# The first layer's products in six steps of 128 rows, twelve squares apart, and the pair sums one step later

## The edit

The seven steps become six of 128 rows each: 117 rows of products as before and 11 more. The products that made the step of 78 rows (39 squares and 39 neighbours) are made by VectorE into `near_sb`; 66 of them go by one DMA per chunk to the last 11 rows of the six stacks. The twelve squares that are left are computed once more on 32 rows for each quarter of a chunk and go through four matmuls on 32 rows (`left_over`), into columns of the `wide` banks that `pair_sums` leaves free. ScalarE copies these out (`keep_left`), and VectorE instead of ScalarE takes the finished chunk to `x1g_sb` while it adds them. The stacks have two full sets of slots in place of a ring of seven; `near_sb` and `left_sb` have one buffer. `pair_sums` and `left_over` stand behind the second step of a chunk, and the slots of other work are moved to fit six steps.

```diff
-TURNS = (13, 0, 26)
+TURNS = (0, 13, 26)
-PAIRED = [(0, 0), (0, 1), (0, 2), (0, 3), (1, 1), (1, 2), (1, 3)]
+PAIRED = [(0, 1), (0, 2), (0, 3), (1, 1), (1, 2), (1, 3)]
 STEPS = len(PAIRED)
 STACK = len(TURNS) * FIELDS
+EXTRA = 128 - STACK
+NEAR = 2 * FIELDS
+LEFT = NEAR - EXTRA * STEPS
-Z_RING = 7
+Z_SLOTS = 2 * STEPS
...
-SELECT_AT = [(2, 0), (2, 1), (2, 2), (2, 2)]
+SELECT_AT = [(2, 5)] * PARTS
-REPEAT_AT = [(2, 1), (2, 3)]
+REPEAT_AT = (3, 0)
 TURN_AT = [[(2, 1), (2, 2)], [(2, 3), (2, 4)]]
...
@@ SyncE, chunk(t, q) @@
                 for j in range(len(TURNS)):
                     if c or j == 2:
                         load_turned(sp, t, q, 0, j)
+                if c > 1:
+                    load_extra(c - 1)
                 for shift in SHIFTS[1:]:
                     if c or shift != FIRST_BY_ACT:
                         load_shifted(sp, t, q, shift)
...
+                if c == 0:
+                    load_extra(0)
+
+            def load_extra(c):
+
+                sp.wait_ge(near_ready, c + 1)
+                wait(sp, w0_done, STEPS * (c - 1))
+                slots = slice(c % 2 * STEPS, (c % 2 + 1) * STEPS)
+                sp.dma_start(z_sb[STACK:, slots, :],
+                             near_sb[LEFT:, :]).then_inc(extra_in[c % 2], 16)
...
@@ VectorE @@
+            def near_products(t, q):
+
+                c = CHUNKS * t + q
+                dve.wait_ge(a_in[q % 2][0], 16 * len(TURNS) * (c // 2 + 1))
+                if c:
+                    dve.wait_ge(extra_in[(c - 1) % 2], 16 * ((c - 1) // 2 + 1))
+                nc.vector.tensor_tensor(near_sb[:, :], rows_of_x(t, q, 0, NEAR), a_sb[0:NEAR, q % 2, 0, :], ALU.mult
+                                        ).then_inc(near_ready, 1)
+
+            def squares(t, q):
+
+                c = CHUNKS * t + q
+                wait(dve, left_done, c - 1)
+                for g in range(GROUPS):
+                    b0 = (q * GROUPS + g) * GROUP
+                    x = s_sb[0:PART, t % 2, b0:b0 + GROUP, :].rearrange("r b d -> r (b d)")
+                    nc.vector.tensor_tensor(squares_sb[g * PART:(g + 1) * PART, c % 2, :], x, x, ALU.mult
+                                            ).then_inc(squares_ready, 1)
+
+            def keep_x1g(c):
+
+                dve.wait_ge(w0_done, STEPS * (c + 1))
+                dve.wait_ge(left_ready, GROUPS * (c + 1))
+                wait(dve, g_done, c - 1)
+                nc.vector.tensor_tensor(x1g_sb[:, c % 2, :, :], acc[c % 2][:, :].rearrange("p (g n) -> p g n", g=GROUPS),
+                                        left_sb[:, :].rearrange("p (g n) -> p g n", g=GROUPS), ALU.add
+                                        ).then_inc(x1g_ready, 1)
+
             def product(t, q, s):
...
-                wait(dve, w0_done, STEPS * c + s - Z_RING + 1)
-                shifted = b_sb[:, q % 2, shift - 1, :] if shift else rows_of_x(t, q, 0, rows)
-                nc.vector.tensor_tensor(z_sb[0:rows, slot, :], shifted, a_sb[0:rows, q % 2, n, :],
-                                        ALU.mult).then_inc(z_ready, 1)
+                wait(dve, w0_done, STEPS * (c - 1))
+                nc.vector.tensor_tensor(z_sb[0:STACK, c % 2 * STEPS + s, :], b_sb[:, q % 2, shift - 1, :],
+                                        a_sb[:, q % 2, n, :], ALU.mult).then_inc(z_ready, 1)
...
@@ VectorE, chunk(t, q) @@
                 c = CHUNKS * t + q
+                near_products(t, q)
+                squares(t, q)
+                if c >= 2:
+                    keep_x1g(c - 2)
                 for s in range(STEPS):
                     product(t, q, s)
...
@@ ScalarE @@
-            def keep_x1g(c):
-
-                act.wait_ge(w0_done, STEPS * (c + 1))
-                wait(act, g_done, c - 1)
-                nc.scalar.copy(x1g_sb[:, c % 2, :, :], acc[c % 2][:, :].rearrange("p (g n) -> p g n", g=GROUPS)
-                               ).then_inc(x1g_ready, 1)
-
-            def keep_g(c):
-
-                act.wait_ge(g_done, c + 1)
-                for r in range(PARTS):
-                    nc.scalar.copy(kept_samples(c)[:, r], summed(r)).then_inc(g_ready, 1)
+            def keep_left(c, r):
+
+                nc.scalar.copy(left_sb[:, r * OUT:(r + 1) * OUT], wide[r][:, SUMS:SUMS + OUT]).then_inc(left_ready, 1)
+
+            def keep_sums(c, r0, r1):
+
+                act.wait_ge(left_done, c + 1)
+                wait(act, x1g_ready, c)
+                wait(act, g_done, c)
+                for r in range(r0, r1):
+                    if c:
+                        nc.scalar.copy(kept_samples(c - 1)[:, r], summed(r)).then_inc(g_ready, 1)
+                    keep_left(c, r)
...
@@ TensorE @@
+            def left_over(c):
+
+                t, q = divmod(c - 1, CHUNKS)
+                pe.wait_ge(squares_ready, GROUPS * (c + 1))
+                if c:
+                    pe.wait_ge(left_ready, PARTS * c)
+                    wait(pe, g_ready, PARTS * (c - 1))
...
+                for g in range(GROUPS):
+                    part = slice(g * PART, (g + 1) * PART)
+                    last = nc.tensor.matmul(wide[g][:, SUMS:SUMS + OUT], squares_sb[part, c % 2, :],
+                                            w0_sb[part, STEPS, :], start=True, stop=True)
+                last.then_inc(left_done, 1)
...
@@ TensorE, chunk(t, q) @@
                     weigh(c, s)
-                    if s == 0:
+                    if s == 1:
+                        left_over(c)
                         if c:
                             pair_sums(c - 1)
+                    if s == 0:
                         if q % 2 == 0:
                             turn_x(t, q)
```

More of the change, by code:

```diff
@@ L38 @@
 COLS = TILE * DIM // CHUNKS
-TURNS = (13, 0, 26)
+TURNS = (0, 13, 26)
 FORWARD = (0, 7)
 SHIFTS = (0, 1, 2, 3)
-PAIRED = [(0, 0), (0, 1), (0, 2), (0, 3), (1, 1), (1, 2), (1, 3)]
+PAIRED = [(0, 1), (0, 2), (0, 3), (1, 1), (1, 2), (1, 3)]
 STEPS = len(PAIRED)
 STACK = len(TURNS) * FIELDS
-ROWS = [STACK if shift else 2 * FIELDS for _, shift in PAIRED]
+EXTRA = 128 - STACK
+NEAR = 2 * FIELDS
+LEFT = NEAR - EXTRA * STEPS
 HEIGHT = STACK + max(SHIFTS)
@@ L53 @@
 EXT = FIELDS + 1
+SUMS = GROUPS * PAIR * EXT
 CTX, H1, H2 = 16, 512, 256
@@ L62 @@
 HOT = max(LOOKED_UP[2:])
-SUM_AT = {(1, 5): 4, (1, 6): 4, (2, 1): 4, (2, 2): 4, (2, 5): 4, (2, 6): 4,
-          (3, 1): 4, (3, 2): 4, (3, 3): 4, (3, 4): 3}
-H1_AT = [(3, 6), (0, 1)]
+SUM_AT = {(1, 4): 4, (1, 5): 4, (2, 1): 4, (2, 2): 4, (2, 4): 4, (2, 5): 4, (3, 1): 5, (3, 2): 5, (3, 3): 5}
+H1_AT = [(3, 5), (0, 1)]
 ADD_AT = (1, 2)
-H2_AT = [(0, 5), (0, 6)]
+H2_AT = [(0, 4), (0, 5)]
 Y_AT = (1, 1)
-LAST_SUM_AT = {(1, 3): 4, (1, 4): 4, (1, 5): 5, (1, 6): 5, (2, 1): 5, (2, 2): 4, (2, 3): 4, (2, 4): 4, (2, 5): 4}
+LAST_SUM_AT = {(1, 2): 4, (1, 3): 4, (1, 4): 5, (1, 5): 5, (2, 1): 5, (2, 2): 4, (2, 3): 4, (2, 4): 4, (2, 5): 4}
 LAST_H1_AT = [(3, 1), (3, 2)]
 LAST_H2_AT = [(3, 4), (3, 5)]
-LAST_Y_AT = (3, 6)
 PICK_AT = [(1, 2), (1, 3), (1, 4), (1, 5)]
 HOT_AT = (0, 3)
-SELECT_AT = [(2, 0), (2, 1), (2, 2), (2, 2)]
+SELECT_AT = [(2, 5)] * PARTS
 NEXT_SELECT_AT = [(0, 3), (1, 2)]
-REPEAT_AT = [(2, 1), (2, 3)]
+REPEAT_AT = (3, 0)
 TURN_AT = [[(2, 1), (2, 2)], [(2, 3), (2, 4)]]
@@ L115, in sem @@
             return ctx.enter_context(nc.semaphore(name))
-        w0_sb = sbuf("w0_sb", [STACK, STEPS, OUT])
+        w0_sb = sbuf("w0_sb", [128, STEPS + 1, OUT])
         w1_sb = sbuf("w1_sb", [OUT, FIELDS, OUT])
@@ L142, in build @@
         a_sb = sbuf("a_sb", [STACK, 2, len(FORWARD), COLS])
-        z_sb = sbuf("z_sb", [STACK, Z_RING, COLS])
+        z_sb = sbuf("z_sb", [128, Z_SLOTS, COLS])
+        near_sb = sbuf("near_sb", [NEAR, COLS])
+        squares_sb = sbuf("squares_sb", [128, 2, COLS // GROUPS])
+        left_sb = sbuf("left_sb", [128, COLS])
         x1g_sb = sbuf("x1g_sb", [128, 2, GROUPS, OUT])
@@ L167, in build @@
             early_hot = early_sbuf("early_hot", [128, small * TILE])
-            w0_other = early_sbuf("w0_other", [STACK, STEPS, OUT])
+            w0_other = early_sbuf("w0_other", [128, STEPS + 1, OUT])
         b_sb = sbuf("b_sb", [STACK, 2, len(SHIFTS) - 1, COLS])
@@ L218, in build @@
         b_in = [[sem(f"b_in_{side}_{shift}") for shift in SHIFTS[1:]] for side in ("even", "odd")]
+        near_ready = sem("near_ready")
+        extra_in = [sem("extra_in_even"), sem("extra_in_odd")]
+        squares_ready = sem("squares_ready")
+        left_done = sem("left_done")
+        left_ready = sem("left_ready")
         z_ready = sem("z_ready")
@@ L267, in summed @@
         def summed(r):
-            return wide[r][:, 0:GROUPS * PAIR * EXT].rearrange("n (g j m) -> n g j m", g=GROUPS, j=PAIR)
+            return wide[r][:, 0:SUMS].rearrange("n (g j m) -> n g j m", g=GROUPS, j=PAIR)
         def rows_of_x(t, q, row, count):
@@ L309, in _ @@
             for weights, dst in ((w0_mn, w0_sb), (w0_nm, w0_other)):
[L310 to L313, removed]
```

(55 more changed lines are left out.)

## The computation

```python
e = stack([tbl_f[ids[:, f]] for f in range(39)], axis=1)      # 1024 x 39 x 16
Xi, res = e, []
for W in (W0, W1):                                            # 1521 x 128, 4992 x 128
    z = einsum('bmd,bnd->bdmn', e, Xi).reshape(B, 16, -1)
    Xi = einsum('bdp,po->bod', z, W)                          # 1024 x 128 x 16
    res.append(Xi)
z = sum(concatenate(res, axis=1), axis=-1)                    # 1024 x 256
h = maximum(concatenate([z, dense_ctx], 1) @ W_top1 + b_top1, 0)
h = maximum(h @ W_top2 + b_top2, 0)
y = h @ W_top3
```

## Baseline

| | before |
|---|---|
| median of 3 runs | 438.22 us (438.15 to 438.87) |
| the profiled execution's own time | 436.24 us |
| span of its profile | 434.1 us |
| TensorE (PE) matmuls busy | 400.7 us, 92% |
| VectorE (DVE) busy | 233.0 us, 54% |
| ScalarE (ACT) busy | 138.8 us, 32% |
| GpSimd (POOL) busy | 239.9 us, 55% |
| DMA moved | 52.57 MB |

### Its profile

The page is one execution under the profiler, slowest core; times in us unless marked ns, Lnnn a source line. Parts: engine busy times, 40 slices in busy tenths (PEclk is TensorE's granted clock), DMA queues, the critical chain, the costliest instruction groups (busy, mean ns, idle before and its releaser), DMA issues.

```text
span 434.1 us, 9987 instructions
## 1 busy us (share of the span) xinstructions
PE 400.7 (92%) x4156; PEld 386.8 (89%) x4156; DVE 233.0 (54%) x389; ACT 138.8 (32%) x254; POOL 239.9 (55%) x238
## 2 busy tenths in 40 slices
PE   0717999998999999999999999999999999999987
PEld 0617999998999999999999999999999999999976
DVE  0767978669345744547354844556453834534111
ACT  3151035422523243333423223334333232322321
POOL 6777778777777777777777777777600000000000
PEclk9977899999999999999999999999999999999999
DMA  5864897874355316540454215540453024330000
GB/s 166 241 146 116 213 226 199 219 229 128 97 150 168 94 21 183 179 126 8 121 163 145 84 46 182 161 119 8 138 181 118 18 72 159 116 100 2 0 2 2
DMA packets 42699, 52.57 MB, mean 121 GB/s; under 512 B 9426, under 2 KB 22526, under 8 KB 42399
## 3 DMA queue, kind: packets, MB, share of 16 engines
q1 hardware_dynamic: 34361, 48.73, 36.9%
q0 software_dynamic: 7488, 1.93, 4.1%
q10 hardware_dynamic: 806, 1.28, 1.2%
HBM read 13.56 MB, written 0.00 MB: 31 GB/s over the span
## 4 chain that ended last, share of the span: by engine, by line
PE 76%; DMA 7%; POOL 5%; issue 4%; DVE 3%; SPq 3%; ACT 2%; DVEq 0%
PE acc L704 38%; PE top_ps L752 14%; PE wide L735 7%; POOL rows_sb L372 5%; DMA a_sb<-s_sb 4%; PE wide L683 4%; PE top_ps L776 3%; SPq L277 3%; PE xg_ps L752 2%; PE xg_ps L717 2%; DMA b_sb<-s_sb 2%; PE wide L820 2%; PE top_ps L767 1%; PE top_ps L766 1%; DVE z_sb L472 1%
## 5 line engine op out<-in xcount | busy, mean ns | idle before, releaser
L372 POOL DMA_INDIRECT rows_sb<-in_tbl,ids_sb x234 | 239.7, 1024 | 73.2 <-issue 71.0
L704 PE MATMUL acc<-w_sb,z_sb 117*128 117x128 f32 (+1 forms) x1792 | 232.8, 278 | 2.9 <-DVE z_sb L472 2.7
L704 PEld LDWEIGHTS acc<-w_sb,z_sb 117*128 117x128 f32 (+1 forms) x1792 | 215.1, 193 | 6.7 <-issue 4.7
L472 DVE TENSOR_TENSOR z_sb<-b_sb,a_sb 117x512 f32<-117x512 f32 x192 | 129.9, 695 | 97.0 <-PE acc L704 86.8
L604 ACT COPY g_sb<-wide 128x320 f32<-128x320 f32 x124 | 74.5, 752 | 63.8 <-PE wide L735 59.3
L752 PE MATMUL top_ps<-g_sb,w_sb 128*128 128x128 f32 x546 | 72.2, 275 | 0.0
L752 PEld LDWEIGHTS top_ps<-g_sb,w_sb 128*128 128x128 f32 x546 | 66.5, 192 | 0.0
L597 ACT COPY x1g_sb<-acc 128x512 f32<-128x512 f32 x32 | 18.8, 586 | 96.7 <-PE acc L704 80.2
L472 DVE TENSOR_TENSOR z_sb<-s_sb,a_sb 78x512 f32<-78x512 f32 x32 | 22.0, 689 | 34.4 <-DMA a_sb<-s_sb 19.2
L735 PE MATMUL wide<-xd_sb,x1g_sb 32*128 32x80 f32 x1024 | 36.4, 278 | 3.7 <-ACT x1g_sb L597 2.0
L735 PEld LDWEIGHTS wide<-xd_sb,x1g_sb 32*128 32x128 f32 x1024 | 31.7, 186 | 8.3 <-ACT x1g_sb L597 3.8
(11 more groups left out here) (85 smaller groups left out, 209.2 us busy)
## 6 DMA issues: line engine op xcount, KB each, us to landing
b_sb<-s_sb SPq DMA_DIRECT2D x95, 234.0 KB
a_sb<-s_sb SPq DMA_DIRECT2D x179, 78.0 KB
rows_sb<-in_tbl,ids_sb POOLq DMA_INDIRECT x234
small_ids_sb<-in_small_ids SPq DMA_DIRECT2D x2, 1152.0 KB
hot_ids_sb<-in_hot_ids SPq DMA_DIRECT2D x5, 384.0 KB
w_sb<-in_w SPq DMA_DIRECT2D x2, 640.0 KB
wt_sb<-in_wt SPq DMA_DIRECT2D x2, 512.0 KB
a_sb<-s_sb ACTq DMA_DIRECT2D x13, 78.0 KB
```

What stands on the lines that cost most here:

```text
L372: nc.gpsimd.indirect_dma_start(rows_sb[:, u, f * DIM:(f + 1) * DIM], None, tables[f], bass.IndirectOffsetOnAxis(ap=ids_sb[:, t, f:f + 1], ...
L472: nc.vector.tensor_tensor(z_sb[0:rows, slot, :], shifted, a_sb[0:rows, q % 2, n, :], ALU.mult).then_inc(z_ready, 1)
L704: last = nc.tensor.matmul(acc[c % 2][:, g * OUT:(g + 1) * OUT], z_sb[0:rows, slot, g * 128:(g + 1) * 128], w0_sb[0:rows, s, :], start=(s = ...
```

## Forecast, written ahead of the run

TensorE was taken to bound the kernel: 438.2 us, less 19.8 for the removed steps, plus 18 for six changes of tile and 10 for the first tiles, gave 446.4 us; predicted 446, range 434 to 458.

## Timing with the edit

The kernel now needs 8.6% more time.

The kernel became slower: 476.38 us (474.32 to 480.3) against 438.55 us (438.15 to 442.71), a ratio of 1.0861 (95% interval 1.0801 to 1.0921). The forecast of 446 us, 434 to 458, had the direction and less than a quarter of the size.

What follows compares the result with a forecast made beforehand.

Steps and rivals of the forecast that it cites:

- What bounds the kernel: Whole kernel before the change: TensorE bounds it, busy 49.70 of 50 us at full clock, VectorE 26.96.
- The gain: TensorE, each of 32 chunks: a 0.90 us step goes, eight small passes cost 0.28 us; 19.8 us gained in all.
- The wait at a change of tile: At the pair sums, TensorE waits 3.0 us for the finished chunk's copy on VectorE; six such changes cost 18 us.
- The first tiles: Start of the run: late third chunk's load, first extra rows and the second tile's crowded DMAs together cost 10 us.
- The sum: Whole kernel: 438.2 - 19.8 + 18 + 10 = 446.4 us.
- VectorE's length: On VectorE before the chunk is kept: 0.69 us near products, four squares of 0.19 us each, addition 0.69 us.

## Afterwards

### Why the prediction was wrong

**The main cause.** At each of the seven changes of tile TensorE stands for 4.2 to 4.7 us at the first step of the tile's last chunk. That step needs the eleven extra rows, and their DMA is issued on SyncE's queue behind the wait for the next tile's turned rows and behind that tile's three loads. The clock is then granted at 0.50 to 0.59 of full speed for another 3.6 us or somewhat more, in which some 1.8 us are lost. That is about 6.1 us each time, about 43 us in all, of which the first lies in the first tiles. With that DMA alone moved ahead of the wait for the new tile the time fell by only 3.3 us, because a second wait of nearly the same end lies beneath it, the one for the copy of the finished chunk on VectorE. With the copy alone moved ahead of VectorE's near products it fell by 1.7. With both moved ahead it fell from 476.4 to 442.9 us.

**What bounds the kernel: right.** TensorE was 49.70 of 50 us busy in the stretch read before. After, it stands idle for 72.0 us of its span in place of 33.4, and it is busy 3.7 us longer, though the work taken out is worth 20.8 us (below): its mean granted clock fell from 0.98 to 0.93.

**The gain: right.** It was put at 0.62 us a chunk, 19.8 us in all, from a step of 0.90 us and 0.28 us for the squares. With the copy moved ahead and the extra rows' DMA left out, so that next to nothing waits there, 22 chunks in the middle of the run were 14.3 us shorter than before, 0.65 us each, which makes 20.8 us for 32. The eight passes of the squares took 0.22 us by the starts of the weight loads in the kernel after, theirs and those of the pair sums behind them:

```profile
259.27 0.31 PEld L772 LDWEIGHTS wide<-w_sb,squares_sb 32*128 32x128 f32 x8
...
259.49 0.99 PEld L796 LDWEIGHTS wide<-xd_sb,x1g_sb 32*128 32x128 f32 x32
```

By the starts of the matmuls it is 0.33 us; the 0.65 us gained a chunk leave 0.24. The Trainium skill, "TensorEngine Tiling (Array Packing)", Key Properties, says that different tiles of the array can load weights and multiply in parallel. The trace agrees: the eight passes of a step on 128 rows take 0.89 us, about four times as long as 0.22.

**The wait at a change of tile: the step that failed.** The forecast followed the semaphore chain of the copy into `x1g_sb` (new tile turned, loads, extra rows, near products, squares, addition, pair sums) and got 3.0 us. The chain is real: with the extra rows sent early it cost 2.4 us of waiting. But the forecast had noted that the extra rows go out behind the new tile's loads, and asked only what VectorE does with them. TensorE itself waits for the same rows two steps earlier. By the forecast's own figures TensorE reaches that step two steps and the small passes before 259.9, at 257.8, and the rows land at 260.7, so it stands there for 2.9 us; the pair sums then come at 262.8, and the copy at 262.9 no longer holds them. So it was luck that the wait followed had the price of the one missed. Their landing was also put too early: from the 1.6 us that the loads took behind their issue, where the extra rows took 3.0 us (issued by 292.13, used at 295.12). The 2.9 us and the 1.4 us of late landing make the 4.3 us that TensorE stood at the step.

**The clock: left out.** No term stood for it. Behind the 4.3 us wait 1.8 us were lost at half clock, and behind the shorter wait of 2.4 us about 3.2 us. Six changes of tile were put at 18 us; at 6.1 us they are 37 us. The middle of the run agrees: it was 39.7 us longer than the same stretch with the DMA left out and the copy moved ahead.

**The first tiles: too small.** The first change of tile was counted with them, and 10 us were set down. Up to the third chunk of the second tile the kernel lost 17.3 us, and 21 without the 3.9 us that six chunks gained there. The first step began at 47.36 in place of 42.24 us, waiting for its extra rows:

```profile
42.24 1.13 PE L704 MATMUL acc<-w_sb,z_sb 78*128 78x128 f32 x8 [2.75 <-DVE z_sb L472]
```

```profile
47.36 2.04 PE L753 MATMUL acc<-w_sb,z_sb 128*128 128x128 f32 x8 [8.69 <-DMA z_sb<-near_sb]
```

The first row is the kernel before, the second the kernel after; its eight passes take 2.04 us, at a granted clock of 0.50 from 47.3 to 53.0. Leaving the extra rows' DMA out, with the copy moved ahead, took 7.6 us off this stretch (against both moved ahead). Another 9.5 us over before remained. There the first step still came 1.8 us late, behind VectorE's near products and squares, and the pair sums waited 5.1 us for the copy on VectorE. The granted clock was 0.73 from 44.0 to 68.5 us and 0.87 from 86.3 to 112.6, against 0.92 and 1.00 in the like stretches before, an estimated 8 us from these numbers. What keeps the clock low there stays open.

**The sum again**, with what was measured: 438.5 - 20.8 + 6 x 6.1 + 21 = 475 us, against 476.4. The 21 is the first tiles' measured loss itself and explains nothing. Of the 30 us by which the forecast was too low, the six waits of 4.3 in place of 3.0 us are about 8, the clock behind them 11 and the first tiles 11; the gain was 1 larger.

**VectorE's length: no matter from the third chunk of the second tile on.** Four squares were put at 0.76 us and took 1.24, and VectorE is 58% busy after. With its work left whole and only the place of the DMA and of the copy changed, the middle of the run was 10 us shorter than before, so there the order counts. In the first tile its length does count: the 1.8 us above.

### What to carry to other kernels

When new data passes through a DMA, list every engine that waits for it, and for each the earliest such wait; then read the issuing queue from there upwards, since a DMA placed behind another tile's semaphore inherits all of that tile's delay. A test that mends one of two waits ending together shows almost nothing (3.3 and 1.7 us here, 33.5 together), so look in the trace for where the wait went before dropping the theory. In this kernel, which keeps TensorE full, the new waits of 2.4 and 4.3 us were paid twice: the wait, and the half clock behind it.

### What the hardware showed

A shorter wait was not cheaper in clock: 4.3 us of standing were followed by 3.6 us at 0.53, and 2.4 us of standing by 6.4 us at 0.50, in kernels that differ only in the place of one DMA issue. The total loss, 6.1 and 5.6 us, was nearly the same. Not every wait was followed by half clock: with that DMA and the copy both moved ahead, the six waits of 0.3 to 1.2 us at the changes of tile in the middle left the granted clock at 1.00. The longest of them, and the 12 us from its end:

```profile
236.62 1.13 PE L755 MATMUL acc<-w_sb,z_sb 128*128 128x128 f32 x8 [1.18 <-issue]
```

```profile
236.60:248.60 12.00, 11.98 (x135) 11.63 (x136) 9.06 (x19) 4.27 (x11) 9.26 (x10) 1.00 0.67 189
```
